# First attention with query and key rows in (dimension, parity, pair) order, merged stack loads, a double-buffered stack in DRAM and a new order list

## The edit

The wrapper still hands over rows in the order (parity, dimension, pair); GpSimd copies the four query and key weight groups and the identity into `w_qk` with columns in the order (dimension, parity, pair) at the start. TensorE permutes the biases through the permuted identity, and the rotary table is loaded in the new order by a broadcast. In the stack in DRAM the stride from one dimension to the next then fits the stride from one slot to the next, so that a load reads 48 equally spaced rows. The stack has two copies, used in turn, and a cut waits for the loads of the block before the last one. The order list is new; the projection `qk` of the first half is one step earlier in it.

```diff
--- before.py
+++ after.py
@@ -116,7 +116,7 @@
         m.qkT = sb("qkT", [P, 2 * SEQ])
 
 
-        m.stack_hbm = dram("stack_hbm", [2, NSLOT, P, SEQ], BF16)
+        m.stack_hbm = dram("stack_hbm", [2, 2, NSLOT, P, SEQ], BF16)
         m.xn_hbm = dram("xn_hbm", [2, NSEQ, P, QT * D])
         m.xnT_hbm = dram("xnT_hbm", [2, NSEQ, P, SEQ])
 
@@ -126,8 +126,11 @@
         m.x_all = ctx.enter_context(nc.semaphore("x_all"))
         m.fills = ctx.enter_context(nc.semaphore("fills"))
 
-        first = [(m.ident, "ident"), (m.w_qkv_a, "w_qkv_a"), (m.rope_a, "rope_a"), (m.b_qk_a, "b_qk_a"),
-                 (m.ident_bf, "ident_bf"), (m.w_o, "w_o")]
+        first = [(m.ident[:], t["ident"]), (m.w_qkv_a[:], t["w_qkv_a"]), (m.ident_bf[:], t["ident_bf"]), (m.w_o[:], t["w_o"]),
+
+                 (m.rope_a[:], t["rope_a"][0:HD * NPAIR].rearrange("(d t) a n -> d t a n", t=NPAIR)[:, 0:1]
+                  .rearrange("d t a n -> d t (a n)").broadcast_to([HD, 2 * NPAIR, 2 * SEQ])),
+                 (m.b_qk_a[:], t["b_qk_a"])]
         tables = [(m.w_conv, "w_conv"), (m.norm_gate, "norm_gate"), (m.w_gate, "w_gate"),
                   (m.w_ffn, "w_ffn"), (m.w_qkv_b, "w_qkv_b"), (m.rope_b, "rope_b"), (m.b_qk_b, "b_qk_b")]
         rows = [(m.b_v_b, "b_v_b"), (m.b_ffn, "b_ffn")]
@@ -140,8 +143,8 @@
             @block.sync
             def _(sp):
                 sp.dma_start(m.x[:, 0:8, :], x_dram[:, 0:8, :]).then_inc(m.x_first, 16)
-                for dst, name in first:
-                    sp.dma_start(dst[:], t[name]).then_inc(m.consts_first, 16)
+                for dst, table in first:
+                    sp.dma_start(dst, table).then_inc(m.consts_first, 16)
                 sp.dma_start(m.b_v_a[:], t["b_v_a"].rearrange("(p o) -> p o", o=1)).then_inc(m.consts_first, 16)
                 sp.dma_start(m.b_o[:], t["b_o"].partition_broadcast(P)).then_inc(m.consts_first, 16)
                 for dst, name in tables:
@@ -220,16 +223,16 @@
 
 
 ORDER_A = [
-    ("rows", 3, 1), ("xnT2", 4, 0), ("scale", -1, 0), ("qk", 0, 0), ("cut", 1, 0), ("read_conv", 4, 0), ("cut", 1, 1),
-    ("read_qk", 0, 0), ("conv", 4, 0), ("ln", -2, 0), ("aggr", -2, 0), ("bn", 4, 0), ("pv", 3, 2), ("sm", 1, 0),
-    ("sm", 1, 1), ("qk", 0, 1), ("read_qk", 0, 1), ("mT", 2, 1), ("read_mT", 2, 1), ("sm", 1, 2), ("sm", 1, 3),
-    ("read_pv", 3, 0), ("pv", 3, 3), ("sm", 1, 4), ("sm", 1, 5), ("read_v", 0, 0), ("read_ctx", 3, 0),
-    ("ctx_scale", 3, 0), ("ctx", 3, 0), ("v", 0, 0), ("rstd", -1, 0), ("sm", 1, 6), ("read_ctxT", 3, 0), ("sm", 1, 7),
-    ("cut_max", 2, 0), ("rstd2", 4, 0), ("ctxT", 3, 0), ("sm", 1, 8), ("proj", 3, 0), ("read_proj", 3, 0),
-    ("xb", 3, 0), ("load", 1, 0), ("load", 1, 1), ("sm", 1, 9), ("stats2", 3, 0), ("sm", 1, 10), ("pv", 2, 0),
-    ("read_mT", 1, 0), ("aggr2", 3, 0), ("mT", 1, 0), ("sm", 1, 11), ("sm", 1, 12), ("cut_max", 2, 1), ("rows", 2, 0),
-    ("read_xnT", -1, 0), ("xnT", -1, 0), ("sm", 1, 13), ("pv", 2, 1), ("scale2", 3, 0), ("sm", 1, 14),
-    ("read_xnT2", 3, 0), ("sm", 1, 15), ("keep", 4, 0),
+    ("xb", 4, 0), ("read_qk", 0, 0), ("xnT2", 4, 0), ("sm", 1, 0), ("sm", 1, 1), ("scale", -1, 0), ("keep", 5, 0),
+    ("conv", 4, 0), ("read_qk", 0, 1), ("ln", -2, 0), ("qk", 0, 1), ("rows", 3, 1), ("read_conv", 4, 0), ("sm", 1, 2),
+    ("aggr", -2, 0), ("read_mT", 2, 1), ("read_pv", 3, 0), ("sm", 1, 3), ("cut_max", 3, 1), ("pv", 3, 2),
+    ("mT", 2, 1), ("pv", 3, 3), ("sm", 1, 4), ("sm", 1, 5), ("ctx", 3, 0), ("read_ctx", 3, 0), ("sm", 1, 6),
+    ("v", 0, 0), ("ctx_scale", 3, 0), ("read_v", 0, 0), ("cut", 1, 0), ("sm", 1, 7), ("cut", 1, 1), ("load", 1, 0),
+    ("read_ctxT", 3, 0), ("sm", 1, 8), ("cut_max", 2, 0), ("ctxT", 3, 0), ("sm", 1, 9), ("rstd", -1, 0),
+    ("read_proj", 3, 0), ("read_mT", 1, 0), ("rstd2", 4, 0), ("proj", 3, 0), ("sm", 1, 10), ("load", 1, 1),
+    ("rows", 2, 0), ("stats2", 3, 0), ("mT", 1, 0), ("sm", 1, 11), ("pv", 2, 0), ("aggr2", 3, 0), ("xnT", -1, 0),
+    ("sm", 1, 12), ("sm", 1, 13), ("bn", 4, 0), ("read_xnT", -1, 0), ("pv", 2, 1), ("scale2", 3, 0), ("sm", 1, 14),
+    ("read_xnT2", 3, 0), ("sm", 1, 15), ("qk", -1, 0),
 ]
 
 DVE_BANK = [("proj", 0), ("qk", 0), ("qk", 1), ("ctx", 0)]
@@ -248,6 +251,7 @@
         def sem(name):
             return ctx.enter_context(nc.semaphore("a_" + name))
 
+        w_qk, b_qk = sb("w_qk", [P, 5, D]), sb("b_qk", [P, 4])
         rest = sb("rest", [P, 2 * SEQ])
         parts = sb("parts", [P, 3, 2 * SEQ], BF16)
         q_stack = sb("q_stack", [P, RING, NPAIR, SEQ], BF16)
@@ -297,6 +301,7 @@
         bn_ok = sem("bn_ok")
         kept = sem("kept")
         wide_ok = sem("wide_ok")
+        turned = sem("turned")
 
         with nc.Block() as block:
             @block.tensor
@@ -340,9 +345,10 @@
                         if not live(b):
                             continue
                         if (what, k) == ("qk", 0) and b == 0:
+                            pe.wait_ge(turned, 5)
                             pe.wait_ge(wide_ok, 1)
-                            nc.tensor.matmul(dve_bank[:, 0:D], m.b_v_wide[:], m.w_o[:], start=True,
-                                             stop=True).then_inc(dve_ps, 1)
+                            nc.tensor.matmul(dve_bank[:, 0:D], m.b_v_wide[:], m.w_o[:], start=True, stop=True)
+                            nc.tensor.matmul(dve_bank[:, D:D + 4], w_qk[:, 4, :], m.b_qk_a[:], start=True, stop=True).then_inc(dve_ps, 1)
                         if (what, k) in DVE_BANK:
                             need(pe, dve_read, dve_turn(s, lag, what, k))
                         if (what, k) in ACT_BANK:
@@ -378,8 +384,7 @@
                         elif what == "qk":
                             pe.wait_ge(act_read, act_turn(s, lag, "xnT") + 1)
                             for i in range(2):
-                                mm = nc.tensor.matmul(dve_bank[:, i * SEQ:(i + 1) * SEQ],
-                                                      m.w_qkv_a[:, (2 * i + k) * D:(2 * i + k + 1) * D], m.xnT[:],
+                                mm = nc.tensor.matmul(dve_bank[:, i * SEQ:(i + 1) * SEQ], w_qk[:, 2 * i + k, :], m.xnT[:],
                                                       start=True, stop=True)
                             mm.then_inc(dve_ps, 1)
                         elif what == "v":
@@ -488,13 +493,15 @@
                                 dve.wait_ge(m.consts_first, m.n_first)
                                 nc.vector.tensor_copy(m.b_v_wide[:], m.b_v_a[:].broadcast_to([P, P])).then_inc(wide_ok, 1)
                                 dve.wait_ge(dve_ps, 1)
+                                nc.vector.tensor_copy(b_qk[:], dve_bank[:, D:D + 4]).then_inc(turned, 1)
+                                dve.wait_ge(turned, 6)
                                 nc.vector.tensor_tensor(m.b_o[:], dve_bank[:, 0:D], m.b_o[:], ALU.add).then_inc(dve_read, 1)
                             dve.wait_ge(dve_ps, dve_turn(s, lag, source, k) + 1)
                             need(dve, qk_ok, 2 * b + k - 1)
                             for i in range(2):
                                 e = nc.vector.scalar_tensor_tensor(
                                     out=m.rope_terms[:, i, k * SEQ:(k + 1) * SEQ], in0=dve_bank[:, i * SEQ:(i + 1) * SEQ],
-                                    scalar=m.b_qk_a[:, 2 * i + k:2 * i + k + 1], in1=m.rope_a[:, i, :],
+                                    scalar=b_qk[:, 2 * i + k:2 * i + k + 1], in1=m.rope_a[:, i, :],
                                     op0=ALU.add, op1=ALU.mult)
                             e.then_inc(dve_read, 1)
                         elif what == "read_ctx":
@@ -533,6 +540,12 @@
 
             @block.gpsimd
             def _(pool):
+                pool.wait_ge(m.consts_first, m.n_first)
+                for g in range(5):
+                    wide = m.w_qkv_a[:, g * D:(g + 1) * D] if g < 4 else m.ident[:]
+                    nc.gpsimd.tensor_copy(w_qk[:, g, :].rearrange("p (d r t) -> p d r t", r=2, t=NPAIR),
+                                          wide.rearrange("p (r d t) -> p d r t", r=2, d=HD)).then_inc(turned, 1)
+
                 def step(s, u):
                     if s == 1:
                         pool.wait_ge(m.consts, m.n_consts)
@@ -595,9 +608,9 @@
                         if not live(b):
                             continue
                         if what == "cut":
-                            need(sp, stack_in, 16 * 4 * b)
+                            need(sp, stack_in, 16 * 4 * (b - 1))
                             need(sp, parts_ok, 2 * b + k + 1)
-                            dst = m.stack_hbm[k].rearrange("s r n -> r s n")
+                            dst = m.stack_hbm[b % 2, k].rearrange("s r n -> r s n")
                             rows = parts[:, :, k * SEQ:(k + 1) * SEQ]
                             for at, n, part in ((0, 3, 0), (3, 2, 1), (5, 1, 2)):
                                 src = rows[:, 0:n] if k == 0 else rows[:, part:part + 1].broadcast_to([P, n, SEQ])
@@ -606,8 +619,7 @@
```

(3 more changed lines are left out.)

## The computation

```python
# x: 32 sequences x 256 tokens x 128 channels
x = x + attn_a(layernorm(x))   # 16 heads of 8, rotary angles on dimensions 2 to 5, biases
x = x + ffn(layernorm(x))      # two gated score branches, top 32 of 128 each
x = x + attn_b(layernorm(x))   # one head of 128, rotary over all dimensions
x = x + ffn(layernorm(x))      # the same weights as above

def attn_a(h):                 # cut to what matters
    q, k, v = heads(h @ Wq + bq), heads(h @ Wk + bk), heads(h @ Wv + bv)
    q, k = apply_3d_rope(q), apply_3d_rope(k)
    p = softmax(einsum('bhqd,bhkd->bhqk', q, k) * 8 ** -0.5)
    return merge(einsum('bhqk,bhkd->bhqd', p, v)) @ Wo + bo
```

## The kernel as it stood

| what | value |
|---|---|
| time, median of 3 runs | 1289.57 us (1289.5 to 1295.8) |
| the profiled execution: own time, span | 1288.67 us, 1286.9 us |
| granted TensorE clock, mean | 0.883 |
| busy: PE, DVE, ACT, POOL | 78%, 81%, 71%, 59% |
| DVE L484, maxima of one score group | 512 times, 686 ns each, 84.4 us idle before |
| of these between 200 and 500 us | 285, sixteen a step |
| PE L326, transposed scores | 1024 matmuls, 277 ns each, 60.2 us idle before |
| loads of the stack, L612 | 64 for queries and 64 for keys, 192 KB each |
| writes of the stack, L604 | 192, 128 and 64 KB |

### Profiler output for the unedited kernel

How to read it: one execution, slowest core, us unless ns; L and a number is a source line. 1 busy time by engine, 2 the same in 40 slices (tenths; PEclk the granted TensorE clock), 3 DMA queues, 4 the chain that set the end, 5 groups by cost and what they waited for, 6 DMA issues and landing times. The chain is left out here.

```text
span 1286.9 us, 27245 instructions
## 1 busy us (share of the span) xinstructions
PE 1008.4 (78%) x7426; PEld 644.6 (50%) x7426; DVE 1046.1 (81%) x4617; ACT 916.2 (71%) x2541; POOL 757.9 (59%) x1486
## 2 busy tenths in 40 slices
PE   2588898888888888986388888888887367777776
PEld 1244444444444444442266666666675245555554
DVE  2578888878888888872589999999995399999996
ACT  1267777777777777765578888888886556666665
POOL 2456656656666666631178888888887134444444
PEclk9589989999999999998599999999999656666667
DMA  6233333333333333320101111111111112222221
GB/s 199 88 107 117 117 101 103 112 98 115 117 118 117 107 112 111 116 85 18 49 22 56 57 57 56 56 57 49 53 48 35 47 53 58 58 58 59 58 58 32
DMA packets 117222, 100.83 MB, mean 78 GB/s; under 512 B 10879, under 2 KB 108624, under 8 KB 117072
## 3 DMA queue, kind: packets, MB, share of 16 engines
q1 hardware_dynamic: 117072, 99.08, 24.9%
HBM read 47.92 MB, written 46.14 MB: 73 GB/s over the span
## 5 line engine op out<-in xcount | busy, mean ns | idle before, releaser
L484 DVE TENSOR_REDUCE nmax<-s_bank 128x2 f32<-128x512 f32 x512 | 334.7, 686 | 84.4 <-PE s_bank L333 82.7
L432 ACT ACTIVATE probs<-st_bank 128x512 f32<-128x512 f32 x512 | 287.4, 599 | 84.8 <-PE st_bank L326 84.5
L326 PE MATMUL st_bank<-q_stack,k_stack 51*128 51x256 bf16 x1024 | 176.4, 277 | 60.2 <-DMA q_stack<-max_rows 29.3
L1010 DVE MATCH_REPLACE8 f_left<-f_top,f_left 128x128 f32<-128x128 f32 x768 | 202.7, 274 | 0.0
L333 PE MATMUL s_bank<-k_stack,q_stack 48*128 48x256 bf16 x1024 | 180.7, 283 | 12.1 <-DMA k_stack<-stack_hbm 9.6
L1006 DVE MAX8 f_top<-f_left 128x8 f32<-128x128 f32 x768 | 164.6, 275 | 0.0
L326 PEld LDWEIGHTS st_bank<-q_stack,k_stack 51*128 51x128 bf16 x1024 | 70.2, 95 | 153.5 <-DMA q_stack<-max_rows 56.7
L360 PE MATMUL pv_bank<-probs,v_aug 128*32 128x256 f32 x2048 | 141.7, 396 | 0.0
L919 ACT ACTIVATE f_e_all<-f_logit,f_neg_top 128x128 f32<-128x128 f32 x256 | 99.8, 398 | 52.5 <-POOL f_neg_top L1088 52.4
L1064 POOL TENSOR_TENSOR f_xb<-x,b_ffn 128x256 f32<-128x256 f32 x64 | 46.6, 729 | 141.6 <-PE f_o_bank L833 139.2
L810 PE MATMUL f_logit_bank<-w_gate,f_xa 65*128 65x256 f32 x256 | 92.7, 497 | 39.9 <-DMA f_xn_f<-xn_hbm 26.7
(11 more groups left out here) (126 smaller groups left out, 2614.6 us busy)
## 6 DMA issues: line engine op xcount, KB each, us to landing
stack_hbm<-parts SPq DMA_DIRECT2D x64, 192.0 KB, 2.1
q_stack<-stack_hbm SPq DMA_DIRECT2D x64, 192.0 KB
k_stack<-stack_hbm SPq DMA_DIRECT2D x64, 192.0 KB
stack_hbm<-parts SPq DMA_DIRECT2D x64, 128.0 KB, 2.1
xn_hbm<-xn SPq DMA_DIRECT2D x64, 128.0 KB, 1.7
xnT_hbm<-xnT SPq DMA_DIRECT2D x64, 128.0 KB, 1.8
f_xnT_f<-xnT_hbm SPq DMA_DIRECT2D x64, 128.0 KB, 2.3
f_xn_f<-xn_hbm SPq DMA_DIRECT2D x64, 128.0 KB, 2.2
```

The source lines that it names most:

```text
L326: st = nc.tensor.matmul(st_bank[:, (k + w) % RING, i, :], k_stack[at:at + ROWS + TOP, w, k // 2, i * P:(i + 1) * P], q_stack[at:at + ROWS ...
L432: nc.scalar.activation(probs[:, k // 2, k % 2].rearrange("p b c -> p (b c)"), st_bank[:, (k + w) % RING].rearrange("p b c -> p (b c)"), AC ...
L484: nc.vector.tensor_reduce(nmax[:, k // 8, :, 1 - k % 2, k // 2 % 4], s_bank[:, k % 2], AX.X, ALU.max, negate=True).then_inc(max_ok, 1)
L1010: nc.vector.match_replace(row(left[:, v], g), top8[:, g, k, :], row(src, g), LOWEST)\
```

## Timing with the edit

New time over old: 0.9731, so faster.

| | before | changed |
|---|---|---|
| time, median of 4 runs | 1291.87 us (1289.5 to 1295.8) | 1256.2 us (1252.69 to 1257.69) |
| ratio | | 0.9731, 95% interval 0.9688 to 0.9774 |
| span of the profiled execution | 1286.9 us | 1255.8 us |
| row maxima of the first attention, first to last start (views below) | 41.8 to 582.9 us | 39.7 to 548.3 us |
| first group statistics of the feed-forward behind it (`gn_mv`) | 614.2 us | 580.7 us |

A forecast was written before the change was run, and what follows sets the result against it. The prediction took a ring through SyncE to bound the first attention's step: 16.5 us against 16.8, about -11 us over 32 steps, plus about 3 us at the start, gives -8 us and 1281 us, range 1244 to 1320.

The forecast's parts named there:

- dearer start: Kernel start: five GpSimd copies in a chain ahead of the first projection and normalization, about +3 us.
- The shorter issue of the merged loads: SyncE's queue, first attention: a pair of loads issues in 0.9 us instead of 1.58 or 1.43.
- the ring: First attention, through SyncE: scores, transpose, rows, cuts, key loads, rows, landing close each step; 16.5 us against 16.8.
- the later transpose: First attention: transpose of the maxima starts 4.4 us after the step's first score matmul instead of 1.60.
- What bounds the step: First attention: neither VectorE nor the matmul is full; a ring through SyncE closes the 16.8 us step.
- Landing falls from 3.6 us to about 2: First attention: time from the end of the maximum rows' issue to the next first scores, with loads over 48 rows.
- The terms of the new ring: First attention: 4.4, 0.75, 1.5, 3.5, 1.9, 0.9, 1.6 and 2.0 us, together 16.5 us.
- the sum: Whole kernel: about -11 us over 32 steps and +3 us at the start give -8 us, 1281 us.
- The new list as a cost: First attention: new order puts two more score groups, the convolution and a probability product before the transpose, 4.4 against 1.60 us.
- The way to the slower side: First attention: landing stays 3.6 us, the later transpose lengthens the ring to 18.1 us, about 1325 us; slower had 0.30.

## Looking back

### Why the prediction was right in mechanism and too small in size

The forecast was 1281 us, 8 us faster, from a step of 16.5 us against 16.8 and a dearer start; measured were 1256.2 us, 35.7 us faster, with a step of 15.9 us against 16.9. The range, 1244 to 1320 us, held the time; its centre missed by 25 us.

**The main cause is that the loads move on more DMA engines at once.** Where each load has six outer pieces, the loads move at 0.3 to 0.4 of the 16 engines' time, for the most part with six packets in flight, and the maximum rows issued behind them, for which the next step's first scores wait, land late: 3.9 us after the end of their issue. The kernel before with one line changed, so that a load has eight outer pieces, took 1245.37 us against 1288.03 us (ratio 0.9657), with an issue time of 0.725 us that had hardly moved, eight packets in flight and a landing of 2.8 us. Undoing only the merge, by 16 unused rows between the slots, took the changed kernel to 1406.56 us (ratio 1.0913), with six packets in flight again, the longer issue of before and a landing of 4.6 us.

The Trainium skill, page "DMA: Bandwidth & Descriptors", section "Why a DMA increments its semaphore by 16 and not by 1", says that a copy runs on the largest number of engines up to 16 that divides the slowest dimension of both sides: by that, six, eight and sixteen for the loads here. The commonest numbers of packets in flight while the loads move, six, eight and sixteen, agree with it; which engines they were, no run here shows.

**The shorter issue of the merged loads, which the forecast also named, has a part that no run separates.** The median terms of the ring between 200 and 500 us are (us; the forecast beside them):

| term | before | changed | forecast |
|---|---|---|---|
| first scores to the transpose of the maxima | 1.6 | 3.6 | 4.4 |
| transpose to the issue of the rows | 0.75 | 0.75 | 0.75 |
| issue of the rows | 1.5 | 1.5 | 1.5 |
| issue of the cuts | 3.5 | 3.0 | 3.5 |
| end of that to the issue of the key loads | 1.8 | 1.4 | 1.9 |
| issue of the key loads | 1.4 | 0.8 | 0.9 |
| issue of the rows behind them | 1.6 | 1.5 | 1.6 |
| landing of these rows | 3.9 | 2.4 | 2.0 |

The landing gives 1.5 us, and what lies between the cuts and the end of the rows' issue some 1.1; the cuts give 0.5, and the later transpose takes 2.0. That leaves 1.1 us, near the 1.0 us by which the step fell.

**What bounds the step: right.** The forecast said that a ring through SyncE (rows, cuts, loads, rows, first scores) sets the step. The idle time before the scores that the rows' DMA ended, between 200 and 500 us, goes with the step: 47.9 us before, 27.1 in the changed kernel, 112.0 with unmerged loads. With merged loads and the old list it was 0.4 us, and there the step was 15.34 us.

**Landing falls from 3.6 us to about 2: right in kind.** Over the steps the median fell from 3.9 to 2.4 us, 1.5 us where 1.6 were forecast.

**The terms of the new ring were too long.** The largest miss is the transpose, put 4.4 us behind the first scores, where it is 3.6; the cuts and the wait for the key loads were each put half a microsecond too long. In some steps the cuts still take up to 4.6 us, so that the average step is longer than the medians add up to. In the profiled executions 32 steps took 32.5 us less, where the sum had 11: that is some 21 us of what was missed.

**The dearer start, +3 us: wrong.** The five GpSimd copies ran from 11.60 us to 12.84 us, while the engine would have waited for the first sequence's statistics until 17.4 us; the first row maxima came at 39.7 us, where they came at 41.8. The sum had put the whole chain of copies ahead of the first projection and normalization. That is another 5 us. The profiled executions differ by 31.1 us, since the later stages gave some back; that the medians differ by 35.7 us is not placed by the profile.

**The new list as a cost: right in sign.** With the old list and merged loads the kernel took 1237.67 us (ratio 0.9599, 0.956 to 0.9637); with the new list and merged loads 1254.73 us against its own 1295.25 us (0.9694, 0.9655 to 0.9732). The new list with merged loads and a single stack copy, run beside the old list, took 1246.25 us, 0.7% more than the old list. That the later transpose is the reason is not shown: with the transpose moved ahead the DMA waits went, but it then waited for ScalarE's reading of a shared PSUM bank, and the kernel took 1263.25 us (0.9739).

**The way to the slower side had the right mechanism and too low a price.** Said was a ring of 18.1 us and 1325 us if the landing stayed at 3.6 us; by its own terms 18.1 us against 16.8 over 32 steps, with the dearer start, comes to about 1334 us. With unmerged loads the ring was 20.8 us in the step shown and the time 1406.56 us. The landing was 4.6 us in the median, and the transpose stood 5.4 us behind the first scores instead of 4.4; in the step shown it was 6.05 us, at a granted clock of 0.56.

**The second stack copy** was given no term, and with a single copy the kernel kept its gain (1246.25 us, ratio 0.9667). Whether the second copy costs some tenths of a per cent is open.

### What to carry to other kernels

Look at the share of the DMA engines while a load on the critical ring is moving: here a share of 0.3 to 0.4 beside stores at 0.9 went with an outer dimension of six, and reordering the access pattern, a one-line swap of two dimensions, was worth some 43 us. Read the GB/s with the share: from six packets in flight to sixteen the share grew 2.6 times and the GB/s 1.7 times. Take the terms of a ring as medians over many steps, since single steps differed by more than a microsecond. When one engine's list and its transfers are changed together, put the list back alone: the gain of the transfers can hide a loss in the list. Before an entry is moved earlier in such a list, look at which bank it shares and who frees that bank.

### What was not expected of the hardware

The issue time on SyncE's queue does not go by bytes: a 192 KB load took 0.768 us in six pieces, 0.725 in eight and about 0.42 merged to 48 rows (medians over 64 query loads), and a 6 KB transfer of the maximum rows 0.73. And six pieces against eight, on otherwise the same kernel, made 3.4% of the whole time: the small transfer of the rows, issued behind the loads, landed 3.9 us after the end of its issue with six and 2.8 us with eight. A 4 KB packet of the loads took 159 ns in the median with six or eight in flight, and 276 ns in the changed kernel, where sixteen were.
